# LayerNorm's scaling moved from ScalarE to GpSimd from the seventeenth tile on

**Profiler page.** How to read it: one execution, slowest core, us unless ns; L and a number is a source line. 1 busy time by engine, 2 the same in 40 slices (tenths; PEclk the granted TensorE clock), 3 DMA queues, 4 the chain that set the end, 5 groups by cost and what they waited for, 6 DMA issues and landing times.

```text
span 1559.5 us, 25960 instructions; the slowest of 8 cores (1550.6 to 1559.5 us)
## 1 busy us (share of the span) xinstructions
PE 1319.6 (85%) x6396; PEld 452.0 (29%) x6396; DVE 1385.6 (89%) x2338; ACT 1327.9 (85%) x1515; POOL 753.3 (48%) x840
## 2 busy tenths in 40 slices
PE   3676769889898899779998799888997899889858
PEld 2221223223232233223332233222332233223224
DVE  5699989899999899998988799998999899898974
ACT  4788989889899899889989799888998899888842
POOL 3211102596137751496134942496326941497582
PEclk9887889999999999999999999999999999999979
DMA  8998366686844354512763145512653135233632
GB/s 239 194 164 168 81 142 148 134 141 145 248 119 136 82 175 143 136 34 79 238 144 82 54 142 174 111 62 88 211 134 82 55 132 179 82 98 106 209 116 81
DMA packets 156116, 206.23 MB, mean 132 GB/s; under 512 B 123139, under 2 KB 123139, under 8 KB 143110
## 3 DMA queue, kind: packets, MB, share of 16 engines
q1 hardware_dynamic: 154438, 185.71, 40.3%
q0 software_dynamic: 1536, 18.88, 9.3%
HBM read 170.99 MB, written 37.76 MB: 134 GB/s over the span
## 4 chain that ended last, share of the span: by engine, by line
issue 33%; PE 26%; DVE 18%; POOL 13%; ACT 5%; DMA 4%; DVEq 1%; SPq 0%; POOLq 0%; ACTq 0%
PE pacc L662 19%; DVE srow L686 6%; DVE srow L682 6%; PE sg L593 5%; POOL x_r L1038 3%; ACT srow L805 2%; DVE st L704 2%; POOL xrT L981 2%; DMA wbuf<-wscr 2%; POOL xkT L993 2%; DVE st L705 2%; PE pacc L653 1%; POOL tmp L1004 1%; POOL optT L1045 1%; POOL rs_t L946 1%
## 5 line engine op out<-in xcount | busy, mean ns | idle before, releaser
L805 ACT ACTIVATE srow<-srow,nm 128x2048 f32<-128x2048 f32 x404 | 808.5, 2004 | 63.2 <-DVE srow L686 62.4
L686 DVE TENSOR_SCALAR_CACHE_REDUCE srow<-sg,nm 128x1024 f32<-128x1024 f32 x404 | 506.8, 1280 | 28.9 <-PE sg L593 25.8
L682 DVE TENSOR_SCALAR_CACHE_REDUCE srow<-sg 128x1024 f32<-128x1024 f32 x404 | 483.8, 1221 | 19.1 <-PE sg L593 13.5
L593 PE MATMUL sg<-kb,qb 64*128 64x512 bf16 x2048 | 320.2, 390 | 133.5 <-DVE srow L686 71.2
L805 ACT ACTIVATE x_ln<-x_ln,nm 128x2048 f32<-128x2048 f32 x108 | 216.9, 2008 | 43.8 <-DVE x_ln L686 43.8
L662 PE MATMUL pacc<-wbuf,optT 128*128 128x512 bf16 x928 | 220.9, 381 | 1.7
L662 PE MATMUL pacc<-hT,wbuf 128*128 128x512 bf16 x768 | 199.5, 406 | 8.4 <-DMA wbuf<-wscr 2.7
L1031 POOL TENSOR_TENSOR opb<-tmp,alpha 128x512 bf16<-128x512 f32 x56 | 58.2, 1044 | 277.1 <-DVE alpha L770 210.4
L662 PE MATMUL pacc<-xkT,wbuf 128*128 128x512 bf16 x544 | 139.0, 402 | 36.6 <-ACT tmp L878 26.8
L593 PEld LDWEIGHTS sg<-kb,qb 64*128 64x128 bf16 x2048 | 63.4, 94 | 365.2 <-issue 365.2
L682 DVE TENSOR_SCALAR_CACHE_REDUCE x_ln<-sg 128x1024 f32<-128x1024 f32 x108 | 132.0, 1222 | 30.4 <-PE sg L593 29.3
(11 more groups left out here) (94 smaller groups left out, 1479.6 us busy)
## 6 DMA issues: line engine op xcount, KB each, us to landing
wbuf<-wscr SPq DMA_DIRECT2D x91, 1024.0 KB, 5.7
x_r<-x_in SPq DMA_DIRECT2D x50, 512.0 KB, 7.9
out_tm<-x_r SPq DMA_DIRECT2D x64, 256.0 KB, 2.7
wscr<-wpk POOLq DMA_DIRECT2D x14, 1024.0 KB, 12.8
hscr<-kb SPq DMA_DIRECT2D x24, 256.0 KB, 8.0
x_ln<-x_in SPq DMA_DIRECT2D x8, 512.0 KB, 11.9
srow<-x_in SPq DMA_DIRECT2D x6, 512.0 KB, 18.3
srow<-wscr SPq DMA_DIRECT2D x3, 1024.0 KB, 5.3
```

The costliest lines, as they stand in the source:

```text
L593: mm = e.matmul(sg[(2 * n + ab) % 3][:, h * 512:(h + 1) * 512], qb[r0:r0 + 64, qo:qo + 128], kb[r0:r0 + 64, ko + h * 512:ko + (h + 1) * 51 ...
L682: e.tensor_scalar(s_rows(r, 0), src, 1.0, BIG, op0=OP.mult, op1=OP.min, accum_out=col).then_inc(s_row, 1)
L686: e.tensor_scalar(s_rows(r, 1), src, 1.0, nm[:, (r % 4) * 2:(r % 4) * 2 + 1], op0=OP.mult, op1=OP.min, accum_out=col).then_inc(s_row, 1)
L805: e.activation(s_full(r), s_full(r), AF.Exp, bias=nm[:, (r % 4) * 2 + 1:(r % 4) * 2 + 2], scale=-1.0, accum_out=zb[:, zc:zc + 1]).then_inc ...
```

**Timings so far.**

| | before |
|---|---|
| time, median of 3 runs (lowest to highest) | 1562.53 us (1560.11 to 1565.36) |
| span of the profiled execution, slowest core | 1559.5 us (cores 1550.6 to 1559.5); its time as a run is not listed |
| VectorE busy | 1385.6 us, 89% |
| ScalarE busy | 1327.9 us, 85% |
| TensorE busy | 1319.6 us, 85% |
| GpSimd busy | 753.3 us, 48% |

**Task.**

```python
def _layernorm(x, axis=-1, eps=1e-5):
    m = jnp.mean(x, axis=axis, keepdims=True)
    v = jnp.var(x, axis=axis, keepdims=True)
    return (x - m) / jnp.sqrt(v + eps)
...
    att = jnp.einsum('blhd,bmhd->blmh', q, k) * scale        # 16 heads of 64
    att = jax.nn.softmax(att, axis=2)
    opt = jnp.einsum('blmh,blhd->blhd', att, v).reshape(b, l, d)
    return opt @ w_out.T + b_out
...
    x_prev = jnp.concatenate([jnp.zeros((B, 1, C), x.dtype), x[:, :-1, :]], axis=1)
    xr = mu_r * x + (1.0 - mu_r) * x_prev
    xk = mu_k * x + (1.0 - mu_k) * x_prev
    r = jax.nn.sigmoid(jnp.einsum('btc,dc->btd', xr, W_r))
    k = jnp.einsum('btc,dc->btd', xk, W_k)
    k_act = jnp.square(jax.nn.relu(k))
    out = r * jnp.einsum('btc,dc->btd', k_act, W_v)
...
    x = x + _L0_attn_ref(_layernorm(x, axis=-1), ...)
    x = x + _L0_ffn_ref(_layernorm(x, axis=-1), ...)
```

**Patch.** The `norm` items from number 16 on leave ScalarE's program and enter GpSimd's, at the same places in the list: one `tensor_scalar` with two per-token factors (times the factor, plus the shift) in place of one `activation`. The same waits go with them; a wait that keeps the tiles in order is added (`s_norm` at least n). Tiles 0 to 15 stay on ScalarE.

```diff
@@ scalar @@
-            elif kind == "norm":
+            elif kind == "norm" and norm_no[item[1:]] < 16:
                 n = norm_no[item[1:]]
                 j = n % 4
-                src = ln1_x(item[2])[0] if item[1] == "ln1" else xr_[item[3]]
                 if 4 <= n < 8:
                     e.wait_ge(s_turn, n - 3)
-                elif 16 <= n < 24:
-                    e.wait_ge(s_turn, n - 7)
-                    e.wait_ge(s_hst[n % 8], 16 * st_of[n - 8])
-                elif 24 <= n < 32:
-                    e.wait_ge(s_hst[n % 8], 16 * st_of[n - 8])
-                elif n >= 36:
-                    e.wait_ge(s_tr[j], 16 * hb_free[n])
                 e.wait_ge(s_rstd, 3 * n + 3)
-                e.activation(hb_tile(n), src[:, :], AF.Identity,
+                e.activation(hb_tile(n), ln1_x(n)[0], AF.Identity,
                              bias=rs_t[:, 4 * j + 2:4 * j + 3], scale=rs_t[:, 4 * j + 1:4 * j + 2]).then_inc(s_norm, 1)
@@ gpsimd @@
+            elif kind == "norm" and norm_no[item[1:]] >= 16:
+                n = norm_no[item[1:]]
+                j = n % 4
+                src = ln1_x(item[2])[0] if item[1] == "ln1" else xr_[item[3]][:, :]
+                if 16 <= n < 24:
+                    e.wait_ge(s_turn, n - 7)
+                if 16 <= n < 32:
+                    e.wait_ge(s_hst[n % 8], 16 * st_of[n - 8])
+                elif n >= 36:
+                    e.wait_ge(s_tr[j], 16 * hb_free[n])
+                e.wait_ge(s_norm, n)
+                e.wait_ge(s_rstd, 3 * n + 3)
+                e.tensor_scalar(hb_tile(n), src, rs_t[:, 4 * j + 1:4 * j + 2], rs_t[:, 4 * j + 2:4 * j + 3],
+                                op0=OP.mult, op1=OP.add).then_inc(s_norm, 1)
```

**Forecast.** VectorE's rows were taken to pace the score windows. Four steps (19 us), blocks 0 and 1 (3 us) and the last block (2 us), less 4 us from the first window, gave +20 us: 1582 us, between 1566 and 1594.

**Effect.** Slower: a run takes 1.3% more time than it did.

The changed kernel takes 1586.05 us (median of 5 runs, 1581.86 to 1624.66), the kernel before, beside it, 1565.13 us (median of 5, 1560.11 to 1627.02). The highest run of each lies some 40 us above the rest (in that of the changed kernel one die ran at a granted clock of 0.88, the other at 0.95), and the ratio leaves these two out: 1.0134, 95% interval 1.0112 to 1.0155, so about 21 us slower.

The account below looks back on a forecast made before the run.

Parts of the forecast that it names:

- this step: Blocks 2, 4, 5, 6: GpSimd does the fourth tile's scaling, then waits for the transposing DMA; 4.8 us each, four times 19 us.
- the delay is lost in full: GpSimd's chain behind LayerNorm's statistics runs mixing and squaring without a gap, so a delay of it should be lost entirely.
- How the delay reaches VectorE: ScalarE waits for GpSimd's squares, 2.66 us at one place; its lateness then holds TensorE, and that VectorE.
- ScalarE's relief: ScalarE loses 48 scalings of 1.23 us, 59 us, but its lateness costs VectorE almost nothing.
- the strongest way to a faster kernel: Attention outputs reach GpSimd sooner, 18.4 us of waiting vanish, squaring's slack hides the DMA wait: 1548 us; faster 0.09.
- blocks 0 and 1: The fourth scaling stands ahead of all mixing on GpSimd: 1.6 us each, 3 us lost.
- block 3: GpSimd waits 11.2 us for TensorE there anyway, so the moved scaling costs nothing.
- The last block: At its end it may lose 2 us.
- The first window's gain: The first window's 16 scalings off ScalarE may give back 4 us.

**Why the prediction was right.**

**The main cause.** Moved alone, the fourth scaling of blocks 2, 4, 5 and 6, four operations of 1.19 us, made the kernel 1.0123 (1.0103 to 1.0143) times as long; with those four back on ScalarE and 44 still on GpSimd the ratio was 1.0013. In those blocks the scaling stands in GpSimd's order behind the mixing of three tiles and directly ahead of the fourth tile's mixing, which reads what a DMA makes of the scaled tile. On ScalarE the scaling (in block 4 at 1022.42 us) and the DMA ran while GpSimd mixed the first three tiles (1018.96 to 1037.69). On GpSimd they come after them: 1.19 us for the scaling and, in block 4, 3.79 us of standing still. The forecast of 1582 us, slower, rested on this step, and the median was 1586.05 us beside 1565.13 us; the forecast added its 20 us to an earlier median of 1562.53 us, and the measured difference was 21 us.

**The size of the step** was put at 4.8 us, four times. Measured from the window's start, the fourth tile's mixing began 4.69 us later in block 4, and the windows of blocks 2, 4 and 5 grew by 4.5 to 4.7 us. Of its two parts, the scaling was estimated at 1.6 us and took 1.19; the DMA with its hand-overs was put at 3.2 us, and GpSimd waited 3.3 us in three of the blocks and 3.8 in block 4. The Trainium skill, GPSIMD Engine Reference, section 4.1 (Engine selection), calls one-input operations there roughly line-rate and two-input ones about twice as slow as on VectorE; the trace agrees in so far as this operation with one tensor input took 1.19 us for 1024 elements a partition, and two-input passes over as many took 2.04; no run here puts the same operation on VectorE.

**That the delay is lost in full** came true: 4.69 us on GpSimd, 4.65 us of window. VectorE, which sets the pace of a window, waited 10.4 us in all of the 174.45 us of block 4's window before, which leaves little to catch up with; that this is why nothing was caught up was not tried by a run.

**How the delay reaches VectorE** was told in the wrong order. The forecast had ScalarE waiting for GpSimd's squares and holding TensorE. The trace shows TensorE held first and directly: its first group of F waited 5.3 us for the mixed tiles in block 4 (0.6 before) and then ran at half clock, 3.57 us instead of 1.89. The later wait for ScalarE, behind the squares, became shorter (2.8 us before the sixth group, 1.8 after), and the sixth group, which had run at the low clock before (3.44 us), ran at full clock (1.89 us for the seven of its eight matmuls that the trace holds). So the stall moved forward, and VectorE's waits for scores in this window grew from 7.6 to 12.3 us, by the 4.7 us of the delay.

**ScalarE's relief** was said to bring almost nothing, and the strongest way to a faster kernel, given as 1548 us, was that VectorE's 18.4 us of waiting for GpSimd's sums would vanish. (The 18.4 us alone would give 1544; the forecast does not say what the other 4 are.) They stayed, at 18.6 us, and with 44 scalings (some 54 us) off ScalarE and the four harmful ones back there, the kernel was no faster than before: ratio 1.0013 (1.0003 to 1.0023).

**The small terms** came out nearly as forecast, all but one. They are too small for one core's trace: block 0's window took 177.1 us on the profiled core of the changed kernel and 181.0 with the four scalings back on ScalarE, though these two kernels do not differ in that block. The traces of all eight cores say more.

- In blocks 0 and 1 the fourth scaling stands on GpSimd ahead of all mixing and was expected to cost 1.6 us each. Block 1's window had a median over the eight cores of 175.0 us in the two kernels that leave that scaling on ScalarE (the one before, and the one with four scalings moved alone) and of 176.2 to 176.3 in the three that have it on GpSimd: 1.3 us. Block 0's window varies more, but its shortest of eight cores was 175.5 us in the first two and 177.1 in the other three: 1.6 us.
- In block 3 nothing was expected, since GpSimd waits there for TensorE anyway. That wait fell from 11.20 to 9.78 us, and the window's median was 182.4 us before and 181.8 after.
- The last block was expected to lose 2 us at its end. From its last row sums to the end of the span the median was 65.0 and 64.7 us with its scalings on ScalarE, and 65.9 to 66.8 with them on GpSimd: 1 to 2 us.
- The first window's gain, put at 4 us, is the term that was mis-sized. Its median over the eight cores was 251.3 and 251.5 us in the two kernels that make those scalings on ScalarE and 249.9 to 251.0 in the three that make them on GpSimd. That is about 1 us, and the cores of one kernel differ by 2 to 7 us; so even this much isn't shown.

So the costs were put a little too high (24 us; with these numbers some 22 to 23), and the gain too high as well (4 us in place of about 1). The two errors set each other off: that the sum of 20 us came within 1 us of the measured 21 is in part luck.

**What to carry to other kernels.**

An engine's mean busy share doesn't tell what a move costs: GpSimd was busy for 48% of the span, and four operations of 1.2 us on it cost 18 us. Before an operation is moved to another engine with a fixed order, look at what stands right behind it there. If the next item needs the moved operation's result by way of a DMA, the engine that used to be served now serves itself, and the DMA's whole round trip enters its chain. Here one line that placed the operation ahead of work that doesn't need it took back 13 of the 21 us, and leaving just those operations where they were nearly all of it.

**What the runs showed of the hardware.**

GpSimd's `tensor_scalar` with two per-partition factors, 128x1024 from f32 to bf16, took 1.19 us (1180 to 1210 ns over 32), less than ScalarE's 1.23 us for the same tile. The Trainium skill, GPSIMD Engine Reference, section 3.1 (Elementwise — side-by-side cycle accounting), gives 1.03 cycles an element for bodies of k ≤ 2 (it does not say what k counts; operations for an element are assumed here), but also about 1.8 as the best case of an unrolled loop, and reckons at 1.2 GHz; from that page the estimates for 1024 elements are 0.88 and 1.54 us. Less the 0.27 us that a one-column operation of the same kind takes in the trace after, the measured time is 0.92 us: it agrees with the first figure and not with the second.

In block 4 a wait of TensorE cost it more than the wait's own length: in the changed kernel it did nothing for 5.30 us, the granted clock was 0.51 (the 1.2 GHz level) over the next 3.6 us, and the group of eight matmuls that then ran took 3.57 us, 1.7 us more than the 1.89 us it takes at full clock. In the kernel before the same was seen after a wait of 2.8 us, where the granted clock was 0.55 over the next 3.6 us and the group took 3.44 us.
